# Eight-core audio tower: new instruction orders on every engine, new PSUM bank assignment, 33 idle matmuls instead of 48

**Profiler page.** How to read it: one execution, slowest core, us unless ns; L and a number is a source line. 1 busy time by engine, 2 the same in 40 slices (tenths; PEclk the granted TensorE clock), 3 DMA queues, 4 the chain that set the end, 5 groups by cost and what they waited for, 6 DMA issues and landing times.

```text
span 62.9 us, 1493 instructions; the slowest of 8 cores (60.1 to 62.9 us)
## 1 busy us (share of the span) xinstructions
PE 57.0 (91%) x435; PEld 38.4 (61%) x435; DVE 43.6 (69%) x229; ACT 33.0 (52%) x101; POOL 13.3 (21%) x24
## 2 busy tenths in 40 slices
PE   5999999999999999999999999999999969999200
PEld 3675788856876997896698344433536436677100
DVE  0074495789869889999899989998032477699600
ACT  2600360689759993399989769960000099500000
POOL 2030052434000444664300000000030016063000
PEclk9999999999999999999999999999999999999965
DMA  0788987200000000000000015300068994000222
GB/s 0 184 138 228 221 175 195 109 16 0 0 0 0 5 0 0 10 0 0 5 0 0 5 37 162 124 10 15 0 149 252 233 237 98 0 0 0 48 65 59
DMA packets 4127, 4.37 MB, mean 70 GB/s; under 512 B 618, under 2 KB 3992, under 8 KB 4120
## 3 DMA queue, kind: packets, MB, share of 16 engines
q1 hardware_dynamic: 3768, 4.02, 26.0%
q10 hardware_dynamic: 352, 0.27, 1.3%
HBM read 4.00 MB, written 0.29 MB: 68 GB/s over the span
## 4 chain that ended last, share of the span: by engine, by line
PE 82%; ACT 4%; DVE 4%; issue 2%; ACTq 1%; DVEq 0%
PE bank L518 21%; PE bank L504 20%; PE bank L343 13%; PE bank L460 6%; ACT hid L657 4%; PE bank L442 3%; PE bank L449 3%; PE bank L402 2%; PE bank L423 2%; PE bank L432 2%; PE bank L408 2%; PE bank L470 2%; DVE prod L1017 2%; PE bank L415 1%; DVE o L1057 1%
## 5 line engine op out<-in xcount | busy, mean ns | idle before, releaser
L657 ACT ACTIVATE hid<-bank,part 128x248 f32<-128x248 f32 (+1 forms) x36 | 16.2, 534 | 8.7 <-PE bank L504 8.5
L504 PE MATMUL bank<-xT,w_sb 64*128 64x248 f32 (+1 forms) x96 | 15.2, 452 | 0.7 <-issue 0.6
L518 PE MATMUL bank<-hid,w_sb 128*64 128x248 f32 (+1 forms) x104 | 14.2, 424 | 0.0
L504 PEld LDWEIGHTS bank<-xT,w_sb 64*128 64x128 f32 x96 | 8.8, 186 | 5.7 <-issue 3.0
L682 POOL TENSOR_TENSOR rstd<-vin,half 124x2 f32<-124x2 f32 x12 | 8.4, 709 | 14.8 <-DVE vin L844 8.1
L518 PEld LDWEIGHTS bank<-hid,w_sb 128*64 128x64 f32 x104 | 7.2, 137 | 6.2 <-issue 3.9
L343 PE MATMUL bank<-const-bfloat16-1.0 128*128 128x256 bf16 x48 | 9.1, 340 | 0.8 <-PEq L1124 0.8
L1009 DVE SCALAR_TENSOR_TENSOR prod<-bank,part,cbc 128x248 f32<-128x248 f32 (+1 forms) x9 | 4.9, 558 | 4.0 <-PE bank L518 2.7
L343 PEld LDWEIGHTS bank<-const-bfloat16-1.0 128*128 128x128 bf16 x48 | 5.6, 122 | 2.6 <-issue 0.7
L1000 DVE TENSOR_SCALAR hid<-bank,part 128x248 f32<-128x248 f32 (+1 forms) x12 | 6.9, 599 | 0.4 <-PE bank L504 0.3
L592 ACT ACTIVATE centred<-h,mv 124x64 f32<-124x64 f32 x14 | 4.1, 350 | 1.1 <-DVE mv L831 1.1
(11 more groups left out here) (110 smaller groups left out, 76.8 us busy)
## 6 DMA issues: line engine op xcount, KB each, us to landing
cbc<-c_dram SPq DMA_DIRECT2D x8, 124.0 KB, 4.0
cbc<-c_dram SPq DMA_DIRECT2D x4, 248.0 KB, 5.1
w_sb<-in_w1T SPq DMA_DIRECT2D x4, 128.0 KB, 3.5
w_sb<-in_w2T SPq DMA_DIRECT2D x1, 512.0 KB, 5.4
x_in<-in_x SPq DMA_DIRECT2D x4, 125.0 KB, 4.4
out<-o SPq DMA_DIRECT2D x4, 56.0 KB
part<-in_by_part ACTq DMA_DIRECT2D x1, 206.0 KB, 3.3
hankel<-in_table_rev SPq DMA_DIRECT2D x1, 108.9 KB, 4.5
```

What stands on the lines that cost most here:

```text
L504: last = nc.tensor.matmul(product(name)[:, cols], w1_sb[half_rows(e2), slot, :], xT[s][half_rows(e2), :], start=True, stop=True)
L518: last = nc.tensor.matmul(ps[C * e2:C * e2 + C, 0:cols.stop - cols.start], w2_sb[:, 2 * pair + e2, k, :], hid[2 * (SLOTS * s + slot) + e2] ...
L657: last = nc.scalar.activation(hid[2 * (SLOTS * s + slot) + e2][:], product(name)[:, cols], ACT.Relu, bias=b1_sb[:, unit:unit + 1])
```

**Old kernel.**

| | before |
|---|---|
| time, median of 3 (lowest to highest) | 64.6 us (64.23 to 65.14) |
| time of the profiled execution | 64.69 us |
| its span on the slowest core (all cores) | 62.9 us (60.1 to 62.9) |
| PE busy | 57.0 us, 91% of the span, 435 matmuls |
| DVE busy | 43.6 us, 69% |
| ACT busy | 33.0 us, 52% |
| POOL busy | 13.3 us, 21% |
| idle matmuls (L343) | 9.1 us in 48 |
| share of PE in the chain that ended last | 82% |

**Task.**

```python
def reference(x, ...):                      # x: 32 x 250 x 128
    h = (conv(sign(x), sign(kernel), taps=3) + bias - moving_mean) * rsqrt(moving_var + 1e-3) + beta   # 32 x 248 x 64
    a = layernorm(layernorm(h)) * ln1_g + ln1_b
    q, k, v = split(a @ qkv_w + qkv_b, 3)
    attn = softmax(q @ k.T + bias_table[rel_idx]) * scale
    h = h + layernorm((attn @ v) @ proj_w + proj_b) * ln2_g + ln2_b
    f = layernorm(h)
    combine = softmax over the 2 largest of (f @ Wg.T + bg)   # 8 experts
    for e in range(8):                                        # hidden 256
        out += combine[e] * (relu(f @ W1[e].T + b1[e]) @ W2[e].T + b2[e])
    return h + out
```

**Change tried.** The reordered lists of all engines, a new `BANKS` table, and `ORDER` entries to fit. In the attention stage the rows now go 0, 3, 1, 2 instead of 0, 3, 2, 1. The opening has 18 idle matmuls instead of 24, and the `warm=` arguments add up to 15 instead of 24. Some work changes engine: `z_T_out(2)` and `x_T_out(3)` go from ACT to DVE, `prob_T_out(1)`, `centre_in(2)` and `x_T_out(1)` from DVE to ACT, `residual(1)`, `residual(3)`, `add_products(0)`, `add_products(4)`, `add_last(0)` and `add_last(1)` from DVE to POOL, `add_last(2)` from POOL to DVE; several keys, values, centrings and relus are swapped between ACT and DVE. The arithmetic of the real work is unchanged. The diff, cut:

```diff
--- before.py
+++ after.py
@@ -44,36 +44,36 @@
 BANKS = [
-    "rows conv3 v1_0 k3_1 s6 pT5 w1_1 gate0_1 xT2 gate2_0 w1_36 w1_27 w1_18 cT2 last0 w1_41 last3".split(),
...
+    "rows zT0 s1 v3_1 k2_0 pT7 pT4 w1_8 y0 w1_25 w1_23 w1_44 last1".split(),
...
 ]
 ORDER = {
-    "stats": "0.0 0.1 0.2 0.3 1.0 2.0 1.3 1.2 2.3 1.1 2.2 2.1",
-    "exps": "1 0 7 6 5 4 2 3",
-    "scaled_eps": "0 3 2 1",
-    "residual": "0 2 1 3",
-    "normalise_ffn": "0 3 2 1",
+    "stats": "0.0 0.1 0.3 0.2 1.0 2.0 1.3 1.1 2.3 1.2 2.1 2.2",
+    "exps": "0 1 6 7 2 3 5 4",
+    "scaled_eps": "0 3 1 2",
+    "residual": "0 1 3 2",
+    "normalise_ffn": "0 3 1 2",
...
@@ -329,7 +329,7 @@
-            combine_broadcast(0); combine_broadcast(1); combine_broadcast(2); store(0); store(2); store(1); store(3)
+            combine_broadcast(0); combine_broadcast(2); combine_broadcast(1); store(0); store(2); store(1); store(3)
@@ -555,19 +555,19 @@
                                             id_twice, start=False, stop=(j == NJ - 1))
                 fills(last, f"out{b}")
 
-            keep_busy(psum[USE["inv"][0]], 24)
+            keep_busy(psum[USE["inv"][0]], 18)
             pe.wait_ge(s_const, 1)
             pe.wait_ge(s_part, 16)
             pe.wait_ge(s_chan, 16)
-            row_spread(); conv(0); inv_rows(); shift(0); qkv_weights(warm=4); conv(1, warm=6); value_weights()
-            shift(1); conv(2); attn_weights(); conv(3); z_T(0); shift(2); shift(3); keys(0, warm=1); values(0)
-            scores(0, warm=3); z_T(1); values(1, warm=6); z_T(3); prob_T(1); z_T(2); prob_T(0); keys(1); keys(3)
-            keys(2); values(3); values(2); scores(3); scores(2); attend(0); prob_T(7); scores(1); prob_T(6); prob_T(5)
-            prob_T(4, warm=1); attend(3, warm=2); prob_T(2); prob_T(3, warm=1); attend(2); x_T(0); attend(1); w1(0)
-            w1(2); w1(6); gate(0); w2(0); w2(1); x_T(3); x_T(2); w1(4); w1(16); gate(2); x_T(1); comb_T(0); w1(18)
-            gate(1); w1(8); w1(13); w1(15); w1(10); w1(9); w1(12); w1(11); comb_T(1); comb_T(2); w2(4); w2(5); w2(2)
-            w2(6); w2_last(0); w2(9); w1(14); w1(20); w1(22); w2_last(2); w2(8); w2(10); w2_last(1); w2_last(3)
-            out_all(0); out_all(2); out_first(3); out_all(1); out_last(3)
+            row_spread(); conv(0, warm=4); inv_rows(warm=1); shift(0); conv(1, warm=2); qkv_weights(warm=1); shift(1)
+            conv(3, warm=1); attn_weights(warm=1); shift(3); value_weights(); z_T(0, warm=4); conv(2); shift(2)
+            keys(0); z_T(1, warm=1); values(0); scores(0); z_T(3); values(1); keys(1); keys(3); values(3); prob_T(0)
+            prob_T(1); z_T(2); scores(3); scores(1); keys(2); attend(0); prob_T(6); scores(2); prob_T(2); prob_T(7)
+            prob_T(3); values(2); attend(3); prob_T(5); prob_T(4); attend(1); x_T(0); attend(2); w1(0); w1(4); w1(6)
+            gate(0); x_T(3); w2(0); w2(2); w1(2); gate(2); w1(16); x_T(2); x_T(1); comb_T(0); w2_last(0); gate(1)
+            w1(14); w1(10); w1(13); w1(18); comb_T(2); w2(8); w2(9); w2(1); comb_T(1); w1(12); w1(9); w1(15); w1(11)
+            w1(20); w1(8); w1(22); w2(5); w2(4); w2(6); w2(10); w2_last(2); w2_last(1); w2_last(3); out_all(0)
+            out_all(2); out_first(3); out_all(1); out_last(3)
 
 
         @block.scalar
@@ -663,14 +663,14 @@
-            row_spread_out(); inv_rows_out(); qkv_weights_out(); centre_in(0); attn_weights_out(); z_T_out(0)
...
+            row_spread_out(); inv_rows_out(); qkv_weights_out(); centre_in(0); attn_weights_out(); centre_in(1)
+            z_T_out(0); centre_in(3); keys_out(0); z_T_out(1); values_out(0); centre_in(2); z_T_out(3); exps(0)
+            exps(1); keys_out(3); prob_T_out(0); prob_T_out(1); exps(6); exps(7); exps(2); exps(3); prob_T_out(6)
...
@@ -715,10 +715,10 @@
-            bn_powers(); residual(0); power(LN_IN, 0); power(LN_IN, 1); power(LN_IN, 3); power(LN_IN, 2)
-            power(LN_ATTN, 0); power(LN_FFN, 0); power(LN_ATTN, 3); power(LN_ATTN, 2); power(LN_FFN, 3)
-            power(LN_ATTN, 1); power(LN_FFN, 2); power(LN_FFN, 1); add_products(1); add_products(2); add_last(2)
-            add_products(5)
+            bn_powers(); residual(0); power(LN_IN, 0); residual(1); power(LN_IN, 1); residual(3); power(LN_IN, 3)
+            power(LN_IN, 2); power(LN_ATTN, 0); power(LN_FFN, 0); power(LN_ATTN, 3); power(LN_ATTN, 1)
+            power(LN_FFN, 3); power(LN_ATTN, 2); power(LN_FFN, 1); power(LN_FFN, 2); add_products(0); add_products(1)
+            add_last(0); add_products(4); add_products(2); add_products(5); add_last(1)
@@ -787,6 +787,9 @@
+            def z_T_out(b):
+                drain(f"zT{b}", zT[b][:], product(f"zT{b}")[:, 0:T], -1.0, 1.0)
+
@@ -794,11 +797,6 @@
-
-            def prob_T_out(i):
-                b, j = i // NJ, i % NJ
-                drain(f"pT{i}", pT[b][:, :, j * T:(j + 1) * T],
-                      product(f"pT{i}")[0:T, 0:NJ * T].rearrange("p (k n) -> p k n", k=NJ))
@@ -850,8 +848,8 @@
-            def centre_in(b):
-                centre(LN_IN, b, h[b][:])
+            def centre_ffn(b):
+                centre(LN_FFN, b, h2[b])
@@ -1056,31 +1054,31 @@
-            bn_variance(); projection_stats(); bn_offsets(); projection_moments(); ln_addend(); projection_centred()
-            kernel_signs(); sign(0); bn_shifted(); bn_gains(); bn_shifts(); bias_stats(); ln_matrix(); conv_out(0)
-            bias_moments(); stats(LN_IN, 0); sign(1); moments(LN_IN, 0); bias_centred(); variance(LN_IN, 0); sign(2)
...
-            x_T_out(2); gate_one_hot(0); gate_parts(0); normalise_ffn(1); relu(9); combine(0); gate_scores(2)
-            gate_largest(2); x_T_out(1); gate_indices(2); gate_difference(2); gate_one_hot(2); relu(36)
-            gate_scores(1); gate_exp_sum(2); gate_largest(1); gate_p1(2); relu(16); gate_difference(1); relu(26)
-            gate_exp_sum(1); gate_indices(1); gate_p1(1); gate_p2(1); relu(20); gate_one_hot(1); gate_p2(2)
-            gate_parts(1); gate_parts(2); combine(2); combine(1); relu(24); relu(23); relu(22); weigh(1); weigh(0)
-            add_products(0); weigh(2); weigh_last(0); add_last(0); weigh(5); weigh(4); weigh(6); add_products(3)
-            weigh(9); weigh(8); weigh_last(2); add_products(4); weigh(10); weigh_last(1); add_last(1); weigh_last(3)
-            finish_half(0); finish_half(2); finish(0); finish(2); finish_half(1); finish(1); finish(3)
+            ln_addend(); projection_stats(); bn_variance(); bn_offsets(); sign(0); ln_matrix(); projection_moments()
+            kernel_signs(); bn_shifted(); bn_gains(); bn_shifts(); projection_centred(); sign(1); bias_stats()
+            bias_moments(); conv_out(0); bias_centred(); stats(LN_IN, 0); sign(3); moments(LN_IN, 0)
...
+            moments(LN_FFN, 2); gate_p1(0); gate_p2(0); variance(LN_FFN, 2); x_T_out(3); gate_parts(0)
+            normalise_ffn(1); combine(0); normalise_ffn(2); gate_scores(2); relu(5); gate_largest(2); x_T_out(2)
+            gate_difference(2); gate_indices(2); gate_one_hot(2); gate_exp_sum(2); gate_p1(2); gate_p2(2)
+            gate_parts(2); combine(2); gate_scores(1); gate_largest(1); relu(29); gate_indices(1); gate_one_hot(1)
+            gate_difference(1); relu(20); gate_exp_sum(1); gate_p1(1); gate_p2(1); relu(37); gate_parts(1); combine(1)
+            weigh(0); weigh(1); weigh_last(0); weigh(2); relu(25); relu(18); relu(31); relu(40); weigh(9); relu(16)
+            relu(44); relu(45); weigh(8); weigh(5); weigh(4); weigh(6); weigh(10); add_products(3); weigh_last(2)
+            weigh_last(1); add_last(2); weigh_last(3); finish_half(0); finish_half(2); finish(0); finish(2)
+            finish_half(1); finish(1); finish(3)
```

More of the change, by code:

```diff
@@ L46 @@
 BANKS = [
-    "rows conv3 v1_0 k3_1 s6 pT5 w1_1 gate0_1 xT2 gate2_0 w1_36 w1_27 w1_18 cT2 last0 w1_41 last3".split(),
[L48 to L54, removed]
+    "rows zT0 s1 v3_1 k2_0 pT7 pT4 w1_8 y0 w1_25 w1_23 w1_44 last1".split(),
+    "conv0 k0_0 v1_0 pT0 s3 v2_0 w1_0 gate0_1 w1_4 cT0 w1_28 w1_27 y8 out0".split(),
+    "inv conv2 zT3 v3_0 k2_1 pT3 at1 gate0_0 w1_5 last0 w1_30 w1_16 last2".split(),
+    "conv1 zT1 k1_0 zT2 pT6 v2_1 w1_1 xT3 w1_32 gate1_0 w1_21 w1_37 y1 w1_18 w1_41 y4 out3".split(),
+    "qkvT k0_1 v1_1 pT1 at0 xT0 w1_12 gate2_1 xT2 gate1_1 w1_26 w1_24 w1_22 w1_45 last3".split(),
+    "conv3 v0_1 k1_1 s6 s4 at3 w1_13 w1_33 w1_20 cT2 cT1 w1_19 w1_40 y5 out2".split(),
+    "kkW v0_0 k3_0 s7 s5 pT5 w1_9 gate2_0 xT1 w1_29 w1_36 y9 y6 out1".split(),
+    "vW s0 k3_1 s2 pT2 at2 y2 w1_31 w1_17 y10".split(),
 ]
@@ L665, in _ @@
             act.wait_ge(s_part, 16)
-            row_spread_out(); inv_rows_out(); qkv_weights_out(); centre_in(0); attn_weights_out(); z_T_out(0)
[L667 to L673, removed]
+            row_spread_out(); inv_rows_out(); qkv_weights_out(); centre_in(0); attn_weights_out(); centre_in(1)
+            z_T_out(0); centre_in(3); keys_out(0); z_T_out(1); values_out(0); centre_in(2); z_T_out(3); exps(0)
```

(35 more changed lines are left out.)

**Outcome.** Change in run time: +9.4%.

| | before | changed |
|---|---|---|
| time, median of 4 (lowest to highest) | 64.87 us (64.23 to 65.18) | 70.39 us (70.30 to 70.53) |
| ratio, 95% interval | | 1.094 (1.086 to 1.101) |
| time of the profiled execution | 64.69 us | 70.35 us |
| its slowest span | 62.9 us | 67.8 us |
| its cores' spans | 60.1 to 62.9 us | five at 59.6 to 60.2, three at 67.5 to 67.8 us |

The account below looks back on a forecast made before the run. TensorE was taken to bound the kernel: 1.28 us and about 1.07 us of idle matmuls removed make 2.35, half given back, so 64.6 - 1.15 = 63.45 us; predicted 63.5 us, range 62.2 to 65.1.

Parts of the forecast that it names:

- TensorE bounds the kernel without a gap: Whole kernel: TensorE has 5.00 busy us of 5 at 15 to 20 us, at least 4.41 in the expert stage.
- The proviso: Condition on the gain: removing idle matmuls shortens the span only if no waits open in their place.
- six opening idle matmuls are worth 1.28 us: Opening: six of 24 idle matmuls removed, at 213 ns each (the 1.2 GHz level), save 1.28 us of TensorE time.
- nine later ones go at 112 to 130 ns: After the opening burst: nine idle matmuls removed, at 112 to 130 ns each, save about 1.07 us.
- half of the total comes back as waits: Opening: half of the 2.35 us of removed idle matmuls is given back, as an estimate.
- the 1.15 us put down: Whole kernel: net gain left of the 2.35 us after half is given back in the opening.
- half of their 1.07: The nine later idle matmuls: about 1.07 us saved, with half of the whole saving taken as given back.
- The slower side: After 18 idle matmuls, near 4.6 us: load wait, slow clock and expert-stage waits end at 66.0 us; slower by over 2%: 0.10.
- 1.5 us of relu waits: Expert stage, in the slower case: a wait or two opens for relu drains, 1.5 us.
- a wait for the loads: Near 4.6 us, in the slower case: TensorE waits for loads; clock stays at 1.2 GHz some 2 us more, costing 1 us.
- The chance of 0.10 for slower: Whole kernel: probability 0.10 of slower by over 2%, beside 0.42 for faster by over 2% and 0.48 for within 2%.
- `add_last(1)` on GpSimd and the new end: End of the kernel: `add_last(1)` moves to GpSimd and the last products come in another order, put at zero.

**Why the prediction was wrong.**

The main cause of the measured outcome is the cut of the opening burst from 24 to 18 idle matmuls. With that cut alone in the kernel before, the time was 70.43 us, against 70.39 for the whole change; with 24 put back in the changed kernel it was 65.47 us. With 18, the span of 12 of 32 core executions was 67.3 us or more, against a median of 59.7 us for the others; with 24 none was longer than 64.0 us. On the three such long cores of the profiled execution TensorE stayed at 1.2 GHz to about 24 us: four idle matmuls took 0.97 us there and 0.55 on a short core, and the long core ended 8.2 us after the short one.

- That TensorE bounds the kernel without a gap, so that only work taken off it can shorten the span: right for the kernel before and for the changed kernel, where the chain that ended last ran through TensorE on all eight cores. This is also why the clock costs all it does: the 8.2 us lost in the opening stood undiminished at the end. The proviso, that no waits open in place of the idle matmuls, is another matter: with 24 put back in the changed kernel, the chain of seven of eight cores ran through the store and the broadcast of the combine weights.
- That six opening idle matmuls are worth 1.28 us of TensorE's time: this is the step that failed. The forecast counted them as time alone and assumed that the rise to 2.4 GHz would come where it had come. The kernel before already showed how late that was. On its slowest core, from which the prediction read its row, the 24 took 5.11 us. On core 0 of the same execution they took 5.28 us, and the first real matmul behind them, the row spread, 0.68 us instead of 0.59, so there none of the 24 was fast:

```profile
0.78 5.28 PE bank L343 x24
6.06 0.68 PE bank L372 x2
```

The slowest core is only 0.17 us below this, so about two of its 24 were fast and its clock rose near 5.7 us, an estimate. A burst of 18 ends at 4.78 us, before the rise there. Three of the eight cores of that execution took 5.11 us or more for the burst and the other five 4.15 to 4.44; three in eight is also the share of long cores with 18.

- That nine later ones go at 112 to 130 ns, and that half of the total comes back as waits: the short cores of the changed kernel had a median span of 59.7 us against 61.5 before, 1.8 us less, more than the 1.15 us put down. But this picks the cores whose clock rose in time. With 18 at the opening in both, the short cores had 60.4 us with the old orders and 59.7 with the new, so the new order and nine idle matmuls fewer are worth 0.7 us; half of their 1.07 would be 0.5. As a forecast of the time it did not come out: with 22 in the burst and no long cores the ratio was 0.990 (0.981 to 1.000), and with 24 there was a loss of 1.4% (0.1 to 2.7%), with waits of up to 4.11 us for the broadcast combine weights.
- The slower side named the right thing, a clock that stays at 1.2 GHz after 18 idle matmuls, but gave it 2 us more at the low level and 1 us of cost, beside 1.5 us of relu waits, for 66.0 us. The low level lasted 18 us more and cost 8.2 us; no relu wait was needed. It also made a wait for the loads the start of it; the chain of core 1 of the changed kernel, a core that stayed low, shows none. On core 4 the first real matmul did wait for a load, and core 4 was a short one (60.2 us):

```profile
5.29 0.63 PE L372 MATMUL bank<-row_one,ones 1*128 1x233 f32 x2 [0.78 <-DMA row_one<-in_by_row]
```

- The chance of 0.10 for slower left out that eight cores draw at once. At 12 in 32 for one core, and if the cores fall independently of one another, all eight escape in (20/32)^8 = 2% of executions. This is an estimate from four executions, each of which had two to four long cores. What is the tail for one core is then the likeliest time of the whole.
- `add_last(1)` on GpSimd and the new end: put at zero. On core 3 of the changed kernel the last instruction starts 2.4 us after the last matmul stretch (53.99 to 56.41), as in the kernel before on its slowest core (56.25 to 58.79, 2.5 us). Right.

**What to carry to other kernels.**

Idle matmuls ahead of the work are to be judged by whether the clock has risen when they end, on the worst core, and not by their time: look at each core's burst, and if on any core all or nearly all of it ran at the 1.2 GHz rate, a shorter one is a risk to be measured. It is no proof of loss: 22 in the changed kernel, on three cores all at the slow rate (4.85 us), left no core long. Put them in one unbroken burst: four moved into it from behind the first real matmul ended the loss, and ten in two groups later did not repair what six at the start secured. Then look at what bounds the kernel once the clock is repaired; here, with 24 put back in the changed kernel, it was a DMA round trip on seven of eight cores. Where the slowest of eight cores is the time, weigh an effect that strikes one core in three as one that strikes always.

**What the runs showed of the hardware.**

The rise comes at different times on the cores of one execution. In the kernel before the 24 idle matmuls took 4.15 us on core 4 and 5.28 on core 0, where none was fast; counted at 213 ns each before the rise and 112 behind it, that puts the rise near 3.7 us on the one (an estimate) and behind the burst's end at 6.06 on the other. The Trainium skill, "TensorE: Matmul & The Clock Gate", Part 1, What's actually happening, states that the activity monitor runs free and does not start again with the kernel, and that the point of the rise therefore varies, by 500 ns either way; the trace agrees that it varies, but by more, from 3.7 to beyond 6.0 us. The Trainium skill, in the same section of that page, puts the cost of the ramp at under 1% of a typical kernel's span; here a rise that did not come early cost 8.2 us of 67.8, 12%, and the measurement decides.

TensorE in a gapless row of real matmuls with a few idle ones between, 5.00 busy us of 5 in each window from 5 to 20 us, stayed at 1.2 GHz for 18 us on core 1 of the changed kernel. So the busy column did not tell whether the clock would rise.

The granted clock of that core reads 1.00 in every window, and in its execution the three slowest cores have a mean clock of 1.000, while four of the five short ones are below that (0.988 to 0.997). Only after a rise did the column show a fall: with 24 idle matmuls at the opening and none between the real ones, it read 0.50 at 10 to 16 us. Before the first rise the level is to be read from the duration of a matmul of known width.
